# A graph network's first layer: eight of 104 edge groups summed by TensorE, on the chip

**Profiler page.** How to read it: one execution, slowest core, us unless ns; L and a number is a source line. 1 busy time by engine, 2 the same in 40 slices (tenths; PEclk the granted TensorE clock), 3 DMA queues, 4 the chain that set the end, 5 groups by cost and what they waited for, 6 DMA issues and landing times.

```text
span 3467.9 us, 60775 instructions
## 1 busy us (share of the span) xinstructions
PE 2320.0 (67%) x14138; PEld 2013.0 (58%) x14138; DVE 1948.8 (56%) x5784; ACT 1668.5 (48%) x3880; POOL 2327.4 (67%) x2123
## 2 busy tenths in 40 slices
PE   3666666653777777764677777567777756777776
PEld 3555555552566666653566666356666645666665
DVE  2222222222366666763577777447777765776676
ACT  2322222221365555633456665446665644665564
POOL 4888888885277777712777776177777705777773
PEclk8655555556899999987889888678888978999998
DMA  8666666665255555504666564365665505555552
GB/s 226 112 101 107 101 107 102 107 102 100 91 152 153 151 154 153 149 3 107 152 156 160 152 156 117 75 162 150 152 161 150 147 12 160 156 157 154 153 157 77
DMA packets 556721, 450.27 MB, mean 130 GB/s; under 512 B 106599, under 2 KB 475410, under 8 KB 556050
## 3 DMA queue, kind: packets, MB, share of 16 engines
q1 hardware_dynamic: 430098, 256.66, 27.4%
q0 software_dynamic: 126464, 191.83, 27.2%
HBM read 395.37 MB, written 52.38 MB: 129 GB/s over the span
## 4 chain that ended last, share of the span: by engine, by line
POOL 49%; issue 22%; PE 11%; DVE 7%; DMA 6%; SPq 2%; ACT 2%; DVEq 1%; POOLq 0%; ACTq 0%
POOL agg_table L575 16%; POOL rowbuf L562 16%; POOL nodebuf L598 12%; POOL rowbuf L598 5%; DMA rowbuf<-kv_table,idx 2%; PE psQ L1522 2%; PE psA L1397 2%; PE psA L1401 2%; DMA nodebuf<-xs_table,src_idx 1%; PE psQ L1409 1%; DVE nodebuf L1028 1%; DVE nodebuf L920 1%; SPq L451 1%; PE psA L1363 1%; DVE stats L1126 1%
## 5 line engine op out<-in xcount | busy, mean ns | idle before, releaser
L562 POOL DMA_INDIRECT rowbuf<-kv_table,idx x832 | 815.1, 980 | 317.8 <-issue 238.7
L598 POOL DMA_INDIRECT nodebuf<-xs_table,src_idx x608 | 598.5, 984 | 348.0 <-issue 179.8
L575 POOL DMA_INDIRECT agg_table<-rowbuf,place x416 | 661.4, 1590 | 172.2 <-issue 121.6
L1319 PE MATMUL psQ<-winbuf,hotT 128*128 128x128 f32 x2496 | 417.6, 319 | 299.9 <-ACT hotT L651 246.0
L651 ACT COPY hotT<-psT 128x512 f32<-128x512 f32 x312 | 182.6, 585 | 835.1 <-PE psT L1309 823.7
L1319 PEld LDWEIGHTS psQ<-winbuf,hotT 128*128 128x128 f32 x2496 | 359.7, 222 | 381.4 <-issue 323.4
L635 ACT ACTIVATE hot<-iota,dst_rel 128x128 f32<-128x128 f32 x1664 | 525.3, 386 | 9.3 <-PE psQ L1409 9.3
L1337 PE MATMUL psA<-hot,msg 128*128 128x128 f32 x1664 | 355.0, 296 | 131.7 <-DVE msg L973 128.0
L920 DVE TENSOR_TENSOR nodebuf<-nodebuf,psA 128x256 f32 x832 | 348.9, 419 | 57.1 <-DVE nodebuf L920 6.2
L1337 PEld LDWEIGHTS psA<-hot,msg 128*128 128x128 f32 x1664 | 263.0, 199 | 170.5 <-DVE nodebuf L920 122.1
L1349 PE MATMUL psA<-msg,score 128*128 128x128 f32 x832 | 203.3, 422 | 207.2 <-issue 146.2
(11 more groups left out here) (229 smaller groups left out, 3974.8 us busy)
## 6 DMA issues: line engine op xcount, KB each, us to landing
winbuf<-xd_table SPq DMA_DIRECT2D x832, 65.0 KB
winbuf<-q_table SPq DMA_DIRECT2D x832, 64.0 KB
nodebuf<-in_src SPq DMA_DIRECT2D x104, 256.0 KB, 3.6
winbuf<-in_x SPq DMA_DIRECT2D x416, 64.0 KB
prod<-rel_table SPq DMA_DIRECT2D x104, 256.0 KB
score<-rel_table SPq DMA_DIRECT2D x104, 256.0 KB, 3.7
rowbuf<-kv_table,idx POOLq DMA_INDIRECT x832
nodebuf<-xs_table,src_idx POOLq DMA_INDIRECT x608
```

The source lines that it names most:

```text
L562: pool.indirect_dma_start(out=rows[s][:, k * width:(k + 1) * width], out_offset=None, in_=table, in_offset=bass.IndirectOffsetOnAxis(ap=id ...
L575: pool.indirect_dma_start(out=agg_table[k], out_offset=bass.IndirectOffsetOnAxis(ap=place[s][:, k:k + 1], axis=0), in_=rows[s][:, k * D:(k ...
L598: pool.indirect_dma_start(out=slot[:, k, :], out_offset=None, in_=xs_table[n][:, :], in_offset=bass.IndirectOffsetOnAxis(ap=src_idx[:, G * ...
L1319: last = mm(psQ[par][:, k * D:(k + 1) * D], hotT[par][:, k, :], window[s][:, k, :], start=True, stop=True)
```

**Old kernel.**

| what | before |
|---|---|
| time, median of 3 runs | 3474.82 us (3463.53 to 3485.34) |
| the profiled execution's own time | 3469.68 us |
| its span | 3467.9 us |
| its granted TensorE clock, mean | 0.811 |
| TensorE busy | 2320.0 us (67%) |
| GpSimd busy | 2327.4 us (67%) |
| VectorE busy | 1948.8 us (56%) |
| ScalarE busy | 1668.5 us (48%) |
| scatters to the four tables | 416, busy 661.4 us, from 34.2 to 838.6 us |
| their share of the chain that ended last | 16% |

**Reference program.**

```python
def _L0_gnn_ref(x, W, b, row, col, vals):
    support = x @ W
    msgs = support[col] * vals[:, None]
    out = jax.ops.segment_sum(msgs, row, num_segments=N)
    return out + b
...
x = _layernorm(x + _L0_gnn_ref(x, L0_gnn_W, L0_gnn_b, src, dst, edge_weight), axis=-1)
x = _layernorm(x + _L1_gnn_ref(x, src, dst, L1_gnn_Wq, L1_gnn_Wk, ...), axis=-1)
x = _layernorm(x + _L2_gnn_ref(x, edge_index, L2_gnn_Wl, L2_gnn_Wr, ...), axis=-1)
x = _layernorm(x + _L3_gnn_ref(x, src, dst, L3_gnn_Wq, L3_gnn_bq, ...), axis=-1)
```

**Patch.** Eight groups (2, 5, ... 23) are not scattered: their weighted rows stay in SBUF. For each chunk of 512 nodes ScalarE makes matrices that have a one where a row's source is that node (a square and a clamp, two tiles to a batch of 1024 columns), and TensorE multiplies the kept rows with them and sums over the 32 tiles; the sums are multiplied with `W` and added to `x` on VectorE, with the bias. This takes place while groups 24 to 97 are scattered. The layer's loops are written out. The loads for later stand in pieces behind the first eleven turns of four groups, and the clearing of the four tables is started by ScalarE.

```diff
 ST = SPAN * G
 SR = GHEADS * ST
 LAG = SPAN + 4
+LEAD = 11
+DENSE = tuple(range(2, 24, 3))
+SENT = tuple(g for g in range(NG) if g not in DENSE)
+DTILES = len(DENSE) * G
+SPOTS = 3
+ROOM = 1024
+WIDTHS = [nb * P for _, nb in CHUNKS]
+BATCHES = [(c, t, ROOM // WIDTHS[c]) for c in range(len(CHUNKS)) for t in range(0, DTILES, ROOM // WIDTHS[c])]
+FROM, UNTIL = DENSE[-1] + 1, NG - 6
+DUE = [FROM + n * (UNTIL - FROM) // len(BATCHES) for n in range(len(BATCHES))]
...
+        spots = [prodbuf[:, :], leakybuf[:, :], nodebuf[:, 6144:6144 + ROOM]]
+        dense_rows = [nodebuf[:, at * G * D:(at + 1) * G * D].rearrange("p (k f) -> p k f", k=G)
+                      for at in (len(DENSE) - 1,) + tuple(range(len(DENSE) - 1))]
+        dense_T = [rowspace[:, i * 4 * P:(i + 1) * 4 * P] for i in range(2)]
+        wide_iota = nodebuf[:, 6144 + ROOM:6144 + ROOM + 4 * P]
+        src_near = sb("src_near", [P, len(CHUNKS), DTILES])
...
-            sp.wait_ge(s_pool, 1)
-            for k in range(G):
-                sp.dma_start(agg_table[k].rearrange("(p r) f -> p (r f)", p=P), zeros).then_inc(s_clear[k], 16)
-
-            def load_rest():
-
...
-                sp.wait_ge(s_colsv, 1)
-                for n, at in enumerate((1, 0, 2)):
+
+            def load_rest(turn):
+                if turn == 0:
+                    sp.wait_ge(s_cols, 1)
+                    sp.dma_start(rel_table.rearrange(by_rows, q=QUARTERS, r=ROWS), rel_rows).then_inc(s_rel, 16)
+                    for j, at in enumerate((0, 1, P, P + 1)):
+                        sp.dma_start(ends_i[:, j, :],
+                                     a["dst"][at:at + P * (TILES - 1) + 1:P].rearrange("(o t) -> o t", o=1)).then_inc(s_edges, 16)
+                elif turn <= 3:
+                    if turn == 1:
+                        sp.wait_ge(s_rel, 16)
+                        sp.wait_ge(s_colsv, 1)
+                    n, at = turn - 1, (1, 0, 2)[turn - 1]
                     for h in range(GHEADS):
                         sp.dma_start(near_dst[h * ST:(h + 1) * ST, n],
                                      a["dst"][at:at + EPAD].rearrange("(c j p) -> j c p", c=NSPAN, j=ST)).then_inc(s_edges, 16)
-                sp.dma_start(xN[:, 0:FULLB, :], a["x"][0:FULLB * P, :].rearrange("(b p) f -> p b f", p=P)).then_inc(s_x, 16)
-                sp.wait_ge(s_pool, 2)
-                sp.dma_start(xN[0:TAILR, FULLB, :], a["x"][FULLB * P:N, :]).then_inc(s_x, 16)
-                for dst, src in weight_loads:
-                    sp.dma_start(dst, src).then_inc(s_wts, 16)
+                elif turn <= 6:
+                    third = FULLB // 3
+                    b = third * (turn - 4)
+                    sp.dma_start(xN[:, b:b + third, :],
+                                 a["x"][b * P:(b + third) * P, :].rearrange("(b p) f -> p b f", p=P)).then_inc(s_x, 16)
+                    if turn == 5:
+                        sp.dma_start(W0[:, :], a["L0_gnn_W"]).then_inc(s_w0, 16)
+                        sp.dma_start(bc_b0[:, :], row("L0_gnn_b").to_broadcast([P, D])).then_inc(s_w0, 16)
+                    if turn == 6:
+                        sp.wait_ge(s_pool, 2)
+                        sp.dma_start(xN[0:TAILR, FULLB, :], a["x"][FULLB * P:N, :]).then_inc(s_x, 16)
+                else:
+                    for dst, src in weight_loads[turn - 7::LEAD - 7]:
+                        sp.dma_start(dst, src).then_inc(s_wts, 16)
 
...
-            def fetch_sources(i, s):
-
-                g = SLOTS * i + s
-                reached(sp, a_send.matched, g - SLOTS + 1)
-                sp.dma_start(sources[s], a["src"][bass.ds(g * (G * P), G * P)].rearrange("(o e) -> o e", o=1)
+            def fetch_sources(q):
+
+                s, g = q % SLOTS, SENT[q]
+                reached(sp, a_send.matched, q - SLOTS + 1)
+                sp.dma_start(sources[s], a["src"][g * (G * P):(g + 1) * (G * P)].rearrange("(o e) -> o e", o=1)
                              .to_broadcast([P, G * P])).then_inc(a_send.sources_landed[s].sem, 16)
-                fetch_window(a_send, a["x"], i, s)
-            turns(sp, fetch_sources, load_rest)
+
+            for g in range(NG):
+                if g in SENT:
+                    fetch_sources(SENT.index(g))
+                fetch_window(a_send, a["x"], *divmod(g, SLOTS))
+                if g % SLOTS == SLOTS - 1 and g // SLOTS < LEAD:
+                    load_rest(g // SLOTS)
+            sp.wait_ge(dense.summed.sem, dense.summed.base + len(BATCHES))
             for k in range(G):
-                sp.wait_ge(a_send.rows_sent[k].sem, a_send.rows_sent[k].base + 16 * NG)
+                sp.wait_ge(a_send.rows_sent[k].sem, a_send.rows_sent[k].base + 16 * len(SENT))
             for c, (b0, nb) in enumerate(CHUNKS):
...
-            for g in range(NG):
-                send(*divmod(g, SLOTS))
+            for q in range(len(SENT)):
+                send(q)
...
-                if behind(i, s):
-                    copy_merged(*behind(i, s))
-
-            def copy_merged(i, s):
-                ns, g, par = a_send, SLOTS * i + s, s % 2
-                act.wait_ge(ns.merged.sem, ns.merged.base + g + 1)
+
+            def keep_rows(g):
+                ns, d = a_send, DENSE.index(g)
+                act.wait_ge(ns.spread_ready.sem, ns.spread_ready.base + g + 1)
+                if d == 1:
+                    for k in range(G):
+                        act.wait_ge(s_clear[k], 16)
                 for k in range(G):
-                    reached(act, ns.rows_sent[k], 16 * (g - SLOTS + 1))
-                nc.scalar.copy(rows[s][:, 0:G * D], psA[par][:, 0:G * D]).then_inc(ns.merged_copied.sem, 1)
+                    last = nc.scalar.activation(dense_rows[d][:, k, :], psQ[g % 2][:, k * D:(k + 1) * D], ACT.Copy,
+                                                scale=weight[:, G * g + k:G * g + k + 1])
+                last.then_inc(ns.spread_used.sem, 1)
+
+            def copy_merged(q):
+                ns, s = a_send, q % SLOTS
+                act.wait_ge(ns.merged.sem, ns.merged.base + q + 1)
+                for k in range(G):
+                    reached(act, ns.rows_sent[k], 16 * (q - SLOTS + 1))
+                nc.scalar.copy(rows[s][:, 0:G * D], psA[q % 2][:, 0:G * D]).then_inc(ns.merged_copied.sem, 1)
+
+            def make_spots(n):
+                c, t, count = BATCHES[n]
+                width, room = WIDTHS[c], spots[n % SPOTS]
+                reached(act, dense.summed, n - SPOTS + 1)
+                for j in range(count):
+                    last = nc.scalar.activation(room[:, j * width:(j + 1) * width], wide_iota[:, 0:width], ACT.Square,
+                                                bias=src_near[:, c, t + j:t + j + 1], scale=-1.0)
+                last.then_inc(a_send.squared.sem, 1)
+                act.wait_ge(a_send.squared.sem, a_send.squared.base + n + 1)
+                nc.scalar.activation(room[:, 0:count * width], room[:, 0:count * width], ACT.Relu, bias=ones[:, 0:1],
+                                     scale=-1.0).then_inc(s_spots, 1)
+
+            def copy_dense(c):
+                reached(act, dense.summed, sum(1 for batch in BATCHES if batch[0] <= c))
+                reached(act, dense_z.z_ready, c - 1)
+                nc.scalar.copy(dense_T[c % 2][:, 0:WIDTHS[c]], up_psum[c % 2][:, 0:WIDTHS[c]]).then_inc(dense.copied.sem, 1)
 
...
+            act.wait_ge(s_pool, 1)
+            for k in range(G):
+                act.dma_start(agg_table[k].rearrange("(p r) f -> p (r f)", p=P), zeros).then_inc(s_clear[k], 16)
             act.wait_ge(s_pool, 5)
             act.wait_ge(s_colsv, 2)
             copy_hotT(a_send, 0, 0)
-            turns(act, send)
-            copy_merged(TURNS - 1, SLOTS - 1)
+            for g in range(NG):
+                if g + 1 < NG:
+                    copy_hotT(a_send, *divmod(g + 1, SLOTS))
+                if g in DENSE:
+                    keep_rows(g)
+                else:
+                    send(g)
+                if g and g - 1 in SENT:
+                    copy_merged(SENT.index(g - 1))
+                if g == FROM:
+                    act.wait_ge(s_near, 1)
+                for n in range(len(BATCHES)):
+                    if DUE[n] == g:
+                        make_spots(n)
+                if g - 2 in FILLED:
+                    copy_dense(FILLED.index(g - 2))
+            copy_merged(SENT.index(NG - 1))
...
+            def widen_iota():
+                for j in range(4):
+                    last = V.tensor_scalar(wide_iota[:, j * P:(j + 1) * P], iota[:, :], float(j * P), None, ALU.add)
+                by_group = src_f[:, :].rearrange("p (g k) -> p g k", k=G)
+                for c, (b0, _) in enumerate(CHUNKS):
+                    last = V.tensor_scalar(src_near[:, c, :].rearrange("p (d k) -> p d k", k=G), by_group[:, DENSE[0]:DENSE[-1] + 1:3, :],
+                                           float(-b0 * P), None, ALU.add)
+                last.then_inc(s_near, 1)
+
```

(159 more changed lines are left out.)

**Estimate beforehand.** The prediction took GpSimd's scatter-adds to set the pace of the changed stage. From 3474.8 us it took 60 for scatters and 5 for early loads and added 15 for feed bubbles: 3425 us, range 3392 to 3470.

**After the run.** The kernel now needs 2.6% less time.

The changed kernel takes 3382.19 us, the median of 4 runs (3380.93 to 3389.76), against 3472.86 us for the kernel before in 4 runs: 90.7 us faster, a ratio of 0.9741 with a 95% interval of 0.9707 to 0.9776. The profiled execution took 3389.76 us, with a span of 3387.8 us.

A forecast was written before the change was run, and what follows sets the result against it.

The forecast's parts named there:

- the charge for a delayed feed: First layer's scatter stage: bubbles in the exchange between ScalarE and TensorE were charged at 15 us.
- the early loads: From 23 to 120 us: 29 us lost beside the loads; spreading them counted as only 5 us gained.
- The scatters: First layer, GpSimd's queue: taking 8 of 104 groups off, at 7.5 us a group, saves 60 us.
- The estimate of the busy times: Scatter stage, per group: TensorE 5.2 us at full clock and ScalarE 6.1 us, both fitting into GpSimd's 7.5 us.
- The clock: Scatter stage: TensorE's clock rises only halfway, feed 9 us a group, 111 us lost, 3521 us; slower by over 1%: 0.09.

**Why the time fell by 91 us and not by 50.**

The prediction had the direction and the largest term right, and its range, 3392 to 3470 us, lay above the measured 3382 us. The main cause of the gain is that GpSimd, which sets the pace of the first layer, issues 384 scatters in place of 416: with all groups scattered again and the rest of the change kept, the kernel took 3445.06 us, 62.9 us more than the changed kernel. The other 29 us (3474.36 us for the kernel before on that chip, less 3445.06 us) come from the spread loads and from the bias. Three terms of the sum were off: the charge for a delayed feed by 11.5 us, the early loads by 12 us, and the bias, which had no term, by 15 us. Together they are 38.5 of the 43 us by which the forecast lay too high.

- **The scatters, 60 us: right.** The prediction read 7.5 us a group from a stretch in which GpSimd waited for nothing else. One scatter takes 1.86 us from issue to issue, 32 make 60 us, and the last scatter moved by 58.0 us when the eight groups were put back.
- **The delay of the feed, 15 us charged: wrong, 3.5 us measured.** The prediction feared that the exchange between ScalarE and TensorE would leave bubbles on the path. With the groups kept and their sums left out the kernel took 3378.67 us, 3.5 us less than with them; the intervals overlap, and in the profiles the last scatter moved by 4.9 us. GpSimd issued 193 scatters from 300 to 660 us with the sums and 194 without. The estimate of the busy times, 5.2 us a group for TensorE at full clock and 6.1 us for ScalarE, was near (270.02/48 = 5.6 and 258.56/48 = 5.4 us), and both lie below the 7.5 us that GpSimd needs. That the up to four groups in flight ahead of GpSimd take up the bubbles is likely, but no run changed their number. In the changed kernel GpSimd's scatters are only 33.3% of the chain of waits from 300 to 660 us, where they were 81.7%, and TensorE's products 37.5%: the feed is close to the limit now, but not beyond it.
- **The clock: right.** The risk that the prediction named, a clock that rises only halfway, didn't come true: the granted clock of that stretch went from 0.56, mostly the lower of its two levels (1.2 and 2.4 GHz), to 0.91, mostly the higher, and back to 0.57 when the sums were left out. So the work itself raised it. The Trainium skill, page "TensorE: Matmul & The Clock Gate", section "What's actually happening", says that the default state is throttled and that activity releases the throttle; the trace agrees with its three clocks.
- **The early loads, 5 us counted: mis-sized, 17 us by the trace.** The prediction saw 29 us lost from 23 to 120 us. Of these, 11 us were only the time before the first scatter at 34.2 us, which remained; the true loss was two waits of GpSimd, 16.23 and 2.47 us. It then wrote most of the gain off, because TensorE fed only 10 groups in 60 us. That was the pace behind a stalled SyncE queue, and not TensorE's own: SyncE had issued no window from 27.18 to 60.73 us, and TensorE stood for 29.5 us until one landed. With the loads spread TensorE did 196 instructions from 23 to 60 us in place of 72, at a clock of 1.00 in place of 0.75, and no wait of GpSimd after its first scatter was over 1.6 us. From 60 to 120 us it did 200 again, but there GpSimd held the feed back: it issued 32 scatters and waited 1.4 us for anything but its own issue, while VectorE waited 46.8 us for scatters to land before it could refill a slot. The 20th scatter started 18.6 us earlier than before, and 1.2 us of this stood already at the first. With the loads put back into one block the kernel took 3407.17 us, 25.0 us more. That is above 17 because one of the first four groups is kept: GpSimd had 8 scatters ahead of the block in place of 12, and its wait grew from 16.23 to 23.98 us.
- **The bias: left out of the sum, 15 us.** The diff turned 25 products of one row, behind the last scatter, into one VectorE addition during the scatters (3.5 us, beside other work), and the prediction had no term for it. With the one-row products put back the kernel took 3397.53 us, 15.3 us more.

Read singly from the profiles, the 60, 17 and 15 us, less 3.5 us for the sums, make 88.5 us, against 90.7 us measured. Undone singly in the changed kernel, loads and bias make 25.0 + 15.3 = 40 us and not 29; 7.4 us of the difference are the four scatters fewer ahead of the block, and the rest is no more than the runs of one kernel differ by. With all three parts undone the time was 0.9989 of that before (0.9973 to 1.0006), so no other part of the change has a share that these runs can show.

**What to carry to other kernels.**

Where one engine's issue sets the pace of a stage, price the work taken from it at that engine's interval, and ask of the work added elsewhere only whether each engine's busy time per step stays under that interval; with several steps queued in front of the slow engine, bubbles in the feed cost little here (3.5 us, where 5.6 and 5.4 us of work a group stood against GpSimd's 7.5 us). Take these busy times at the clock that the added work brings. A feed rate read beside a stalled queue is the rate of the queue, so look first for what stood in the queue. And price every line of a diff that leaves the stretch behind the last transfer, however small: here 25 products of one row cost 15.3 us there.

**What the runs showed of the hardware that was not expected.**

- A product of one row between products of 128 rows took nearly as long as two of 128 rows, and made its neighbours as slow: in float32 with 128 columns at full clock, products alternating between 128 rows and one started 0.42 us apart from the second on, and with 128 rows in both 0.22 us apart (the bias as a product of one row and of 128 rows, behind each product with `W`). The Trainium skill, page "TensorEngine Tiling (Array Packing)", section "Key Properties", says that changing the tiling mode drains TensorE. Whether a one-row product takes another mode is not shown by any run here; the doubled interval of both kinds would agree with it.
- More work on TensorE made the old work on it faster: with the sums beside them, the 128-wide merge products took 0.33 us in place of 0.51 us, at a granted clock of 0.91 in place of 0.56.
